# A pipelined attention and mixture-of-experts kernel: the output projection one tile later, and a new order of work on four engines

**Profiler page.** One profiled execution on the slowest core, in us unless ns is written; L12 is line 12 of the kernel. 1 busy time (PEld: TensorE's weight loads), 2 busy tenths in 40 slices (PEclk: granted clock), 3 DMA queues, 4 the chain that ended last, 5 costly groups with the idle time before them and its releaser, 6 DMA issues.

```text
span 730.1 us, 28283 instructions
## 1 busy us (share of the span) xinstructions
PE 644.5 (88%) x9490; PEld 566.0 (78%) x9490; DVE 544.0 (75%) x1709; ACT 439.2 (60%) x1165; POOL 439.2 (60%) x824
## 2 busy tenths in 40 slices
PE   4499999999999999999999999999984299999993
PEld 2388878878787788878788878878772299999993
DVE  6267787877878777877887787777773488888983
ACT  2376666557665665666666665656651177777771
POOL 2245456656556656655666565656644478888884
PEclk9999999999999999999999999999996599999997
DMA  3656553334334344334434443344311644544440
GB/s 96 187 155 174 153 148 103 105 100 127 103 99 105 102 113 115 105 102 114 111 101 105 107 123 101 105 107 115 90 57 57 219 124 135 146 138 141 143 119 14
DMA packets 119219, 85.17 MB, mean 117 GB/s; under 512 B 15927, under 2 KB 113481, under 8 KB 118976
## 3 DMA queue, kind: packets, MB, share of 16 engines
q1 hardware_dynamic: 112144, 65.31, 33.8%
q0 software_dynamic: 6528, 17.72, 7.0%
q10 hardware_dynamic: 432, 0.61, 0.2%
HBM read 51.97 MB, written 32.16 MB: 115 GB/s over the span
## 4 chain that ended last, share of the span: by engine, by line
PE 69%; DVE 14%; issue 5%; ACT 4%; POOL 3%; DMA 3%; SPq 1%; POOLq 0%; DVEq 0%; ACTq 0%
PE ring L909 15%; PE m_ps L882 10%; PE ring L1078 9%; PE ring L980 6%; PE o_ps L950 6%; PE o_ps L1088 4%; PE f_ps L1088 4%; PE f_ps L924 4%; PE ring L1019 3%; DVE scoresT L634 2%; PE o_ps L944 2%; PE m_ps L1061 2%; DVE den L700 2%; DVE o_n L702 2%; DVE den L698 1%
## 5 line engine op out<-in xcount | busy, mean ns | idle before, releaser
L634 DVE TENSOR_TENSOR scoresT<-ring,causal 128x1024 f32<-128x1024 f32 x128 | 155.5, 1216 | 1.8 <-PE ring L909 0.9
L909 PE MATMUL ring<-qk 64*128 64x128 f32 x2048 | 135.4, 280 | 6.8 <-ACT kf L510 6.8
L909 PEld LDWEIGHTS ring<-qk 64*128 64x128 f32 x2048 | 120.5, 187 | 17.3 <-ACT kf L510 9.5
L564 ACT ACTIVATE qk<-ring 128x1024 f32<-128x1024 f32 x128 | 123.5, 1020 | 8.8 <-PE ring L980 8.8
L410 POOL CAST parts<-qkT 128x256 bf16<-128x256 f32 x64 | 25.2, 394 | 155.7 <-ACT qkT L575 155.7
L484 POOL DMA_INDIRECT out_x<-scoresT,res_i x72 | 71.5, 994 | 30.4 <-issue 16.5
L980 PE MATMUL ring<-stack,proj_st 96*128 96x256 bf16 x512 | 76.2, 276 | 8.7 <-DMA stack<-parts_dram 8.7
L950 PE MATMUL o_ps<-scoresT,vaug 128*32 128x128 f32 x2048 | 78.8, 275 | 0.0
L461 POOL DMA_INDIRECT dispatch<-stage,slot_i x64 | 65.9, 1030 | 12.4 <-issue 2.4
L536 ACT ACTIVATE o_sb<-o_ps 128x256 f32<-128x256 f32 (+1 forms) x65 | 26.7, 410 | 72.9 <-PE o_ps L950 54.9
L980 PEld LDWEIGHTS ring<-stack,proj_st 96*128 96x128 bf16 x512 | 54.6, 107 | 15.2 <-issue 5.4
(11 more groups left out here) (184 smaller groups left out, 1659.1 us busy)
## 6 DMA issues: line engine op xcount, KB each, us to landing
parts_dram<-parts SPq DMA_DIRECT2D x192, 64.0 KB
stack<-parts_dram SPq DMA_DIRECT2D x64, 192.0 KB, 2.9
stack<-parts_dram SPq DMA_DIRECT2D x64, 128.0 KB, 3.0
xt<-dispatch SPq DMA_DIRECT2D x36, 200.0 KB
qk<-dispatch SPq DMA_DIRECT2D x36, 200.0 KB
x_in<-in_L_attn_x SPq DMA_DIRECT2D x64, 64.0 KB, 2.9
stack<-parts_dram SPq DMA_DIRECT2D x64, 64.0 KB, 3.3
w_sb<-in_L_ffn_w SPq DMA_DIRECT2D x16, 256.0 KB, 3.3
```

The lines of the kernel that those rows point to most:

```text
L564: a.activation(qk[nxt][:, 4 * k:4 * k + 4, :, :].rearrange("p j s t -> p (j s t)"), ring[:, bank:bank + 2, :].rearrange("p b c -> p (b c)" ...
L634: v.tensor_tensor(scoresT[cur][:, k, :, :, :].rearrange("p h j t -> p (h j) t"), ring[:, bank:bank + 2, :].rearrange("p h (j t) -> p (h j) ...
L909: last = mm(ring[:, bank + h, P * (j % 4):P * (j % 4) + P], qk[cur][rows, j, 1, :], qk[cur][rows, j, 0, :], start=True, stop=True, tile_po ...
```

**Starting point.**

- median of 3 runs: 732.4 us
- the profiled execution's own time: 731.9 us
- its span: 730.1 us
- PE busy: 644.5 us (88%)
- VectorE (DVE) busy: 544.0 us (75%)
- ScalarE (ACT) busy: 439.2 us (60%)
- GpSimd (POOL) busy: 439.2 us (60%)
- PE in the chain that ended last: 69% of the span

**Task.**

```python
h = _layernorm(x) * (1 + ca) + sa
q, k, v = split(h @ qkv_w + qkv_b)                 # 16 heads of 8
q_prime, k_prime = relu(q @ proj), relu(k @ proj)  # 64 features per head
kv_cumsum = cumsum(k_prime[..., None] * v, axis=tokens)
context = einsum('bhlm,bhlmd->bhld', q_prime, kv_cumsum)
norm = einsum('bhlm,bhlm->bhl', q_prime, cumsum(k_prime, axis=tokens))
x = x + ga * ((context / (norm[..., None] + 1e-06)) @ out_w + out_b)
h = _layernorm(x) * (1 + cb) + sb
e = argmax(h @ gate_w.T + gate_b + expert_bias)
x = x + gb * (relu(h @ w1[e] + b1[e]) @ w2[e] + b2[e])
```

**Change tried.** The projection of tile n-1, which was the last thing PE did in step n, is done in step n+1 (as tile n-2) right behind the transpose of the normed input, and the ranking products stand just before it. What follows the projection moves: the scaled h and its transpose are of tile n-3, gating is in steps 3 and 7 of eight, scattering is of tile n-9, and the phase has two more steps, one at each end. PE's transpose of the normalised output (`o_n`) now stands behind the first natural keys and the turning of the state.

On DVE both masks follow the key features at once; then come the statistics of the first layer norm (one tile earlier), the x1 chain (x1, its statistics), the output norm, the logits, the end of the x1 chain, v, the first norm, and only then the remainder of the gate chain. On ACT the q and k copies move to the step after, behind its key features, the square root of the first norm moves ahead of the state copy, and that of the second norm goes between the two feature ReLUs. The statistics tiles `mv1` and `std1` get two buffers.

```diff
-            return n - 1 if isinstance(n, int) and n > TILES + 1 else n
+            return n if n <= TILES else TILES + 1
...
-        FIRST, LAST = -4, TILES + 7
+        FIRST, LAST = -5, TILES + 8
...
+                if u == 2 and exists(-2):
+                    wait(pool, s["proj_ready"], n - 2)
+                    g.tensor_tensor(wo_now[:, :], wo_sb[:, :], mod_bc[:, gr, 0, :], ALU.mult).then_inc(s["wo_set"], 1)
+                if exists(-3):
...
+                    g.tensor_tensor(h_tmp[:, :], xn2[:, :], mod_bc[:, grp(-3), 2, :], ALU.mult).then_inc(s["h_steps"], 1)
...
-                if u == 1 and exists(-1):
...
-                if exists(-2):
...
-                if exists(-1):
...
+                if exists(-2):
...
+                if exists(-9):
...
+                if exists(2):
+                    act.wait_ge(s["v_done"], n + 3)
+                    wait(act, s["split_steps"], 4 * n + 2)
+                    a.activation(qkT[:, cur, 0, :], m1_ps[:, 0:P], ACT.Identity, bias=qb_col[:, 0:1]).then_inc(s["qk_done"], 1)
+                    a.activation(qkT[:, cur, 1, :], m1_ps[:, P:2 * P], ACT.Identity, bias=kb_col[:, 0:1]).then_inc(s["qk_done"], 1)
...
-                if exists(-2):
...
-                    a.activation(std2[:, 0:1], mv2[:, 1:2], ACT.Sqrt, bias=eps_ln[:, 0:1]).then_inc(s["std2_done"], 1)
+                if exists(4):
+                    act.wait_ge(s["ln1_stats"], 2 * (n + 4) + 2)
+                    wait(act, s["ln1_norm"], 2 * (n + 2) + 2)
+                    a.activation(std1[:, cur:cur + 1], mv1[:, cur, 1:2], ACT.Sqrt, bias=eps_ln[:, 0:1]).then_inc(s["std1_done"], 1)
...
-                gates = u in (2, 6) and exists(-6)
+                gates = u in (3, 7) and exists(-7)
...
-                if exists(-2):
...
-                    a.activation(h2T[:, (u - 2) % TEAM, :], m2_ps[:, 0:P], ACT.Copy).then_inc(s["h2T_done"], 1)
-                if exists(4):
...
-                    a.activation(std1[:, 0:1], mv1[:, 1:2], ACT.Sqrt, bias=eps_ln[:, 0:1]).then_inc(s["std1_done"], 1)
+                    a.activation(h2T[:, (u - 3) % TEAM, :], m2_ps[:, 0:P], ACT.Copy).then_inc(s["h2T_done"], 1)
...
-                    for k, bank in enumerate((near, far)):
...
+                    features(0)
+                if exists(-2):
+                    act.wait_ge(s["ln2_steps"], 5 * (n - 2) + 3)
+                    a.activation(std2[:, 0:1], mv2[:, 1:2], ACT.Sqrt, bias=eps_ln[:, 0:1]).then_inc(s["std2_done"], 1)
+                if exists(1):
+                    features(1)
...
-                if exists(3):
...
-                    a.activation(qkT[:, nxt, 0, :], m1_ps[:, 0:P], ACT.Identity, bias=qb_col[:, 0:1]).then_inc(s["qk_done"], 1)
-                    a.activation(qkT[:, nxt, 1, :], m1_ps[:, P:2 * P], ACT.Identity, bias=kb_col[:, 0:1]).then_inc(s["qk_done"], 1)
...
+                    mask(0)
+                    mask(1)
+                if exists(5):
+                    k = (u + 5) % UNROLL
...
+                    v.bn_stats(stats1[:, :], x_in[k][:, :]).then_inc(s["ln1_stats"], 1)
...
+                    v.bn_aggr(mv1[:, nxt, :], stats1[:, :]).then_inc(s["ln1_stats"], 1)
...
-                if exists(0):
-                    mask(0)
...
-                    v.reciprocal(std2[:, 1:2], std2[:, 0:1]).then_inc(s["ln2_steps"], 1)
...
-                    v.tensor_scalar(xn2[:, :], stage[(u - 2) % UNROLL][:, COL_X:COL_X + E], mv2[:, 0:1], std2[:, 1:2],
...
-                    mask(1)
...
-                    v.bn_stats(stats1[:, :], x_in[k][:, :]).then_inc(s["ln1_steps"], 1)
...
-                if u in (2, 6) and exists(-6):
...
+                if u in (3, 7) and exists(-7):
...
+                if exists(-2):
...
+                    v.reciprocal(std2[:, 1:2], std2[:, 0:1]).then_inc(s["ln2_steps"], 1)
...
+                    v.tensor_scalar(xn2[:, :], stage[k][:, COL_X:COL_X + E], mv2[:, 0:1], std2[:, 1:2],
...
+                if exists(3):
...
+                    v.tensor_tensor(vaug[k][:, 0:HEADS * VH].rearrange("p (h d) -> p h d", h=HEADS)[:, :, 0:HD],
...
+                if exists(4):
...
+                    v.reciprocal(std1[:, 2 + cur:3 + cur], std1[:, cur:cur + 1]).then_inc(s["ln1_norm"], 1)
...
+                    v.tensor_scalar(xn1[:, cur, :], x_in[k][:, :], mv1[:, cur, 0:1], std1[:, 2 + cur:3 + cur],
...
+                if u in (0, 4) and exists(-8):
...
+                    v.reduce_sum(slot[:, :], pos_m[:, :, :], AX.X).then_inc(s["rank_steps"], 1)
...
+                    v.tensor_copy(slot_i[:, u:u + TEAM], slot[:, :]).then_inc(s["rank_steps"], 1)
...
+                if u in (3, 7) and exists(-7):
...
                     v.reduce_max(top[:, :], logits[:, :, :], AX.X).then_inc(s["gate_steps"], 1)
...
-                    v.reciprocal(std1[:, 1:2], std1[:, 0:1]).then_inc(s["ln1_steps"], 1)
...
-                    v.tensor_tensor(vaug[k][:, 0:HEADS * VH].rearrange("p (h d) -> p h d", h=HEADS)[:, :, 0:HD],
...
-                    pe.wait_ge(s["h2T_done"], n - 2)
+                    pe.wait_ge(s["h2T_done"], n - 3)
...
+                ranks = u in (0, 4) and exists(-8)
+                if ranks:
...
+                    pe.wait_ge(s["gate_steps"], 6 * team + 6)
+                    pe.wait_ge(s["onT_done"], min(n - 1, TILES))
+                    pe.wait_ge(s["ln2_steps"], 5 * min(n - 3, TILES - 1) + 1)
                     mm(m2_ps[:, 384:416], earlier[:, :], onehot[:, :, :].rearrange("p c e -> p (c e)"), start=True, stop=False,
...
+                if exists(-2):
+                    pe.wait_ge(s["onT_done"], n - 1)
+                    pe.wait_ge(s["wo_set"], grp(-2) + 1)
+                    mm(m2_ps[:, P:2 * P], onT[:, :], wo_now[:, :], start=True, stop=True).then_inc(s["proj_ready"], 1)
...
+                    features(0)
...
+                if exists(-3):
+                    pe.wait_ge(s["h_steps"], 2 * (n - 3) + 2)
+                    pe.wait_ge(s["ln2_steps"], 5 * min(n - 2, TILES - 1) + 1)
+                    if ranks:
+                        pe.wait_ge(s["rank_steps"], 5 * team + 2)
+                    tp(m2_ps[:, 0:P], stage[(u - 3) % UNROLL][:, 0:E]).then_inc(s["h2T_ready"], 1)
+                if exists(1):
...
+                if exists(-1) or gates:
...
+                        last = tp(m2_ps[:, k * P:(k + 1) * P], o_sb[:, k, :])
...
+                if exists(3):
...
+                    mm(m1_ps[:, 0:P], wqkv_sb[:, 0:E], hT[:, :], start=True, stop=True)
...
+                if exists(1):
+                    pe.wait_ge(s["feat_done"], 2 * (n + 1) + 1)
+                    natural_keys(0)
...
+                        last = tp(o_ps[:, k * P:(k + 1) * P], f_sb[:, k, :])
...
-                    pe.wait_ge(s["onT_done"], n)
-                    pe.wait_ge(s["wo_set"], grp(-1) + 1)
-                    mm(m2_ps[:, P:2 * P], onT[:, :], wo_now[:, :], start=True, stop=True).then_inc(s["proj_ready"], 1)
...
+                    tp(m2_ps[:, 0:P], o_n[:, :, :].rearrange("p h d -> p (h d)")).then_inc(s["onT_ready"], 1)
+                if exists(1):
+                    natural_keys(1)

```

More of the change, by code:

```diff
@@ L183, in adaln_block @@
             "pool_consts", "dve_setup", "pe_setup", "act_setup",
-            *(f"x_in{k}" for k in range(UNROLL)), "ln1_steps", "std1_done", "xT_ready", "hT_done", "qkv_ready", "qk_done", "v_done",
+            *(f"x_in{k}" for k in range(UNROLL)), "ln1_stats", "ln1_norm", "std1_done", "xT_ready", "hT_done", "qkv_ready", "qk_done", "v_done",
             "split_steps", "parts_out", "feat_ready", "feat_done", "nat_ready", "nat_act_done", "nat_dve_done",
@@ L307, in step @@
                     k = (u + 6) % UNROLL
-                    sp.wait_ge(s["ln1_steps"], 4 * (n - 2) + 4)
+                    sp.wait_ge(s["ln1_norm"], 2 * (n - 2) + 2)
                     sp.wait_ge(s["xg_done"], n - 1)
@@ L404, in grp @@
                     return gr + (u + k) // UNROLL
+                if u == 2 and exists(-2):
+                    wait(pool, s["proj_ready"], n - 2)
+                    g.tensor_tensor(wo_now[:, :], wo_sb[:, :], mod_bc[:, gr, 0, :], ALU.mult).then_inc(s["wo_set"], 1)
+                if exists(-3):
+                    t, k = n - 3, (u - 3) % UNROLL
+                    wait(pool, s["h_steps"], 2 * t)
+                    pool.wait_ge(s["ln2_steps"], 5 * t + 5)
+                    g.tensor_tensor(h_tmp[:, :], xn2[:, :], mod_bc[:, grp(-3), 2, :], ALU.mult).then_inc(s["h_steps"], 1)
+                    pool.wait_ge(s["h_steps"], 2 * t + 1)
+                    wait(pool, scattered[k], 16 * grp(-3))
+                    g.tensor_tensor(stage[k][:, 0:E], h_tmp[:, :], mod_bc[:, grp(-3), 1, :],
+                                    ALU.add).then_inc(s["h_steps"], 1)
                 if exists(2):
@@ L418, in step @@
                                     ALU.subtract).then_inc(s["split_steps"], 1)
-                if isinstance(n, int) and n == 0:
+                if n == 0:
                     pool.wait_ge(s["mod_first"], 16)
```

(128 more changed lines are left out.)

73 lines of the change are left out of this document (13 added, 60 removed).

**After the run.** Slower: a run takes 3.4% more time than it did.

The changed kernel takes 757.6 us (median, 755.62 to 758.88) against 732.77 us for the kernel before in the same comparison: a ratio of 1.0336, interval 1.03 to 1.0373. It is slower by about 25 us.

The account below looks back on a forecast made before the run. PE was taken as the bound, busy 188.14 of 200 us. Of 22.7 us named idle in 400, 16 were kept as gain: 21 us over the 525 us phase, less about 1 for the longer pipeline, 732.4 - 20 = 712 us, range 702 to 724.

Parts of the forecast that it names:

- A better order can only take away PE's idle time: Attention phase: PE, busy 188.14 of 200 us, sets the pace; reordering can only remove its idle, about 11.9 us in 200.
- The waits for the normalised output and the logits go: PE's waits for DVE's short chain, 7.8 and 4.8 us in 400, should mostly go by running behind PE work.
- The 5.9 us for the key features go: PE's 5.9 us in 400 go: gate chain's tail behind v, ACT's key features ahead of q and k copies.
- The 4.2 us for the scaled h go: PE's wait of 4.2 us in 400 goes, since the scaled h is made a step earlier than wanted.
- ACT leaves no slack and costs 0.1 to 0.2 us in part of the steps: ACT's feature ReLUs: 0.63 us slack ahead of the scores shrinks to almost nothing; scores sometimes wait 0.1 to 0.2 us.
- the strongest way to a slower kernel: ACT's second square root and later q and k copies cost 0.6 us every step: about 745 us; slower given 0.05.

**Why the prediction was wrong.**

The forecast was 712 us, with 0.91 for faster, and the kernel took 757.6 us against 732.8.

**The main cause.** The changed kernel is 25 us slower because DVE reaches the key features (`kf`) too late. Its half of them is DVE's first operation of a step, and the second half of the scores waits for it. The late projection reaches DVE only behind both masks of the scores, so the reciprocal and the normalisation of x1 (0.5 us), which used to run between the masks, now stand in every step ahead of the next key features; behind a rank step the two operations that finish a team's slots (the slot pair) stand there too, which they did not before. At the same time PE's new order brings the scores nearer to the normalised output: that ended 1.33 us ahead of the first score matmul and now ends 0.73 us ahead of it. DVE had 0.44 us to spare there and has none left. From the first score matmul to the state sums a plain step (neither behind a gate step nor behind a rank step) takes 2.25 us instead of 1.99. With the reciprocal and the normalisation of x1 alone moved behind the key features the kernel took 729.2 us instead of 757.6, and the plain steps were at 1.99 us again. With the team operations alone moved (the five small operations that choose the experts, here the end of the gate chain, and the slot pair) it took 730.4 us; the end of the gate chain stood ahead of the key features in the kernel before too, so this shows what DVE's queue there costs, and not that the change put all of it there. With both moved it took 723.1 us.

**"A better order can only take away PE's idle time."** This was the frame of the forecast, that PE was 94% busy and its idle of 11.9 us in 200 was all that could change. An order can add idle as well: it rose to 18.9 us. PE was the busiest engine, but DVE, at 79%, was tightly packed just where its result was wanted. The forecast named ACT alone as what is new and put DVE's path to the key features at nothing.

**The waits for the normalised output and the logits go: right.** They fell from 12.6 us in 400 to 0.9. Over the steps of tiles 8 to 62 they fell from 15.6 us to 1.0.

**The 5.9 us for the key features go: wrong, and this is the step that failed.** The forecast said that the gate chain's end moves behind v and that ACT does its key features earlier. ACT's did come earlier. But DVE has its own half of the key features, and moving the gate chain's end behind v and the first norm leaves it ahead of that half. Behind a gate step of the kernel before, DVE's half ended 1.04 us after the first score matmul and ACT's 1.59 us after it, so with ACT's half early DVE's was the next to wait for; in the changed kernel it ends 2.31 us after. There the wait became 1.29 us, and in 400 us the scores waited 19.8 us for DVE. In eight steps the stretch from the first score to the state sums grew from 17.4 to 21.5 us, 4.1 us, or 28 us over the 55 steps of tiles 8 to 62.

**The 4.2 us for the scaled h go: right for that wait, and a new one took its place.** The transpose of h no longer waits for GpSimd. In the rank steps, those in which a team's rows are ranked, it waits 0.87 us for DVE to read the rank sums, which are in the same bank as the output of the transpose and which DVE takes up only behind x1 and its two statistics operations. Before, the rank products and the projection were the last of PE's step, and a whole score stretch lay between them and the next write. With shorter ones in the other steps, the idle ahead of this transpose is 14.2 us over the 55 steps, against 5.0 before. With the statistics put behind the rank reads the 0.87 us fell to 0.33 and the kernel took 747.0 us. The Trainium skill, on its page "PSUM — Partial Sum Buffer", in the section "PSUM bank collisions raise a hardware error", says to guard PSUM by bank and quadrant and not by address, since the hardware doesn't arbitrate. By that rule the wait follows from the bank and can only be shortened by reading sooner or by another bank; no run here shows a collision.

**ACT leaves no slack and costs 0.1 to 0.2 us in part of the steps: right in kind, and small.** The second feature ReLU ended 0.05 us ahead of the first score matmul, where it had ended 0.64 us ahead, and PE idled 0.1 us there in most steps, 4.2 us over tiles 8 to 62. With the square root taken from between the ReLUs, on top of all DVE's moves but the rank reads, the kernel took 720.2 us against 723.1, a difference within the spread. The forecast saw the strongest way to a slower kernel here, in ACT; it was in DVE. Its 745 us for that way don't follow from its own terms either: 64 steps of 0.6 us are 38 us, and 745 us would leave 26 us of saving, more than the 20 that it forecast in all.

**The sum.** In the profiled executions tiles 8 to 62 take 25.2 us longer. Lost are 28 us in the score stretches, 9 us ahead of the transposes of h, 4 us ahead of the first scores, and 3 us in two steps in which the granted clock had fallen. Gained are 15 us at the normalised output and the logits. Before rounding these make 30 us; some 5 us less in PE's other work are not assigned. The steps ahead of tile 8 add 2 us.

With the three groups of DVE operations moved (the reciprocal and the normalisation of x1 and the team operations behind the key features, the rank reads ahead of the statistics) and the late projection kept, the kernel took 712.2 us, 2.8% less than the kernel before. That this is the forecast's number is chance: the forecast had none of these moves in it. Nor is it shown that the gain lay in the projection and PE's order, since no run makes the moves in the kernel before. Its score stretch behind a gate step was 2.74 us against 1.99, some 10 us over the 55 steps, and a rival that stands untested is that the moved end of the gate chain would have taken these away without the late projection.

The single moves gave 27, 28 and 11 us and all together 45. About 10 of the missing 21 us are in the score stretches, where in the steps behind gate and rank steps either of the first two moves takes away much of the same wait (3.3 and 3.7 us of eight steps' stretches singly, 5.5 together). Each single run also took 3 to 5 us less over the first eight steps and had no step at the lower clock in the phase behind them, 3 us, and these count only once. The rest was not resolved.

The Trainium skill, on the page "Trainium Architecture — The Big Picture", in the section "Inside one NeuronCore", says that each engine has its own instruction stream and that the streams meet only at semaphores. The trace agrees: `kf` waited in DVE's order behind operations that nothing on PE needed yet, with its input ready, and PE stood for 1.29 us.

**What to carry to other kernels.**

When work is moved in a software pipeline, list for each engine what stands between the last input it gets from the busiest engine and the next result that engine wants from it, and compare this sum with the time that the busiest engine leaves, before and after. Here DVE had 0.44 us to spare and got 0.5 us more work with 0.6 us less room (its last result ahead of the scores ended 1.33 us before them and then 0.73 us). Put the result that is waited for first, and the operations with a whole step of slack behind it.

Don't take a list of waits for the whole account. A delay inside a group of matmuls that is shorter than what their modelled ends cover is booked as busy; here it was 0.26 us in every plain step. The length of the same group in the two kernels (2.06 against 2.32 us) shows it.

**What the hardware showed that was not expected.**

Taking 0.5 us of DVE work from ahead of the key features gave 28 us, and about a quarter of it came from places where the waits had shown nothing: the plain steps went from 7.83 and 8.13 us to 7.58 and 7.87, some 0.26 us in each of four of eight steps, which is 1.0 of the 3.7 us that eight steps became shorter.

The granted clock fell in the attention phase of some profiled executions and not of others. In the profiled execution of the changed kernel it was at 0.5, the 1.2 GHz level, for a few microseconds from 92, 235 and 512 us on; in that of the kernel before at no time between 39 and 550 us. In the steps of tiles 24 and 56, where the second and the third lie, the step took 11.85 us against 10.26 for the same step elsewhere. Ahead of these two PE had waited 1.3 us for `kf`, and ahead of the first 2.2 us for the stacked parts from DRAM. Twelve other steps had nearly the same wait for `kf` (0.9 to 1.3 us) without a fall, so what brings it on isn't shown. The four executions of the changed kernel fit it: the two longest, 758.8 and 758.9 us, have a mean clock of 0.966, the others, 756.4 and 755.6 us, of 0.969 and 0.971.
